# Second layer of a graph network: the turned x kept from the output stage for the stage of the gates

## What was changed

The output stage writes its turned x a second time, into columns 64 to 191 of the group's tiles in the sums, which it has read by then. The gates' stage takes x for its matmuls from there: the VectorE copy of x, its four transpositions and the ScalarE copy back are gone. The turned `out` alternates between two PSUM banks, so that TensorE waits for the copy of two groups before, not of the last group. TensorE's program of this stage is written out group by group, without a loop.

```diff
--- before.py
+++ after.py
@@ -1297,6 +1297,8 @@
                     act.wait_ge(turned, base + b)
                     wait(act, out_psum, base + (b - 2))
                     nc.scalar.copy(xT[0:C1, r], s.bank(TURN + 2)[0:C1, :])
+                    nc.scalar.copy(tiles_of(sums, base + (b - 1))[0:C1, :, C:C + P],
+                                   s.bank(TURN + 2)[0:C1, :].rearrange("p (t n) -> p t n", t=GRP))
                     nc.scalar.copy(aggT0[:, r], s.bank(TURN))
                     nc.scalar.copy(aggT1[:, r], s.bank(TURN + 1)).then_inc(agg_turned, 1)
                 if group_live(base, b, 0):
@@ -1349,8 +1351,10 @@
     y, square = sums[:, :, C:2 * C], sums[:, :, 2 * C:3 * C]
     wk = Carver(s.work)
     Wih, Whh = wk.f32(3 * C)[0:C1, :], wk.f32(4 * C)[0:C1, :]
-    o, x = (wk.f32(2 * GRP * C1).rearrange("p (r t f) -> p r t f", r=2, t=GRP) for _ in range(2))
-    oT, xT = (wk.f32(2 * GRP * P).rearrange("p (r n) -> p r n", r=2) for _ in range(2))
+
+    xT = sums[0:C1, :, C:C + P]
+    o = wk.f32(2 * GRP * C1).rearrange("p (r t f) -> p r t f", r=2, t=GRP)
+    oT = wk.f32(2 * GRP * P).rearrange("p (r n) -> p r n", r=2)
     rz = wk.f32(2 * GRP * 2 * C).rearrange("p (r t f) -> p r t f", r=2, t=GRP)
     new, diff = (wk.f32(2 * GRP * C).rearrange("p (r t f) -> p r t f", r=2, t=GRP) for _ in range(2))
     names = ("loaded", "ones", "inputs_ready", "turned", "turned_back", "gates_psum", "gates_ready", "new_steps",
@@ -1397,8 +1401,7 @@
                 if group_live(base, b, 0):
                     g = base + b
                     wait(dve, turned, g - 1)
-                    v.tensor_copy(o[:, b % 2, :, 0:C], tiles_of(sums, g)[:, :, 0:C])
-                    v.tensor_copy(x[:, b % 2], tiles_of(s.Xv, g)).then_inc(inputs_ready, 1)
+                    v.tensor_copy(o[:, b % 2, :, 0:C], tiles_of(sums, g)[:, :, 0:C]).then_inc(inputs_ready, 1)
                 if group_live(base, b, 4):
                     dve.wait_ge(totalled, q4 + 1)
                     v.tensor_scalar(group_col(total, q4), group_col(total, q4), 1.0 / C, None, ALU.mult).then_inc(averaged, 1)
@@ -1445,8 +1448,7 @@
                     r = b % 2
                     act.wait_ge(turned, base + (b + 1))
                     wait(act, gates_psum, base + (b - 1))
-                    nc.scalar.copy(oT[0:C1, r], s.bank(TURN)[0:C1, :])
-                    nc.scalar.copy(xT[0:C1, r], s.bank(TURN + 1)[0:C1, :]).then_inc(turned_back, 1)
+                    nc.scalar.copy(oT[0:C1, r], s.bank(TURN + r)[0:C1, :]).then_inc(turned_back, 1)
                 if group_live(base, b, 1):
                     q, r = base + (b - 1), (b - 1) % 2
                     act.wait_ge(gates_psum, q + 1)
@@ -1475,19 +1477,19 @@
                 if group_live(base, b, 0):
                     g, r = base + b, b % 2
                     pe.wait_ge(inputs_ready, g + 1)
-                    wait(pe, turned_back, g)
-                    turn_group(nc, s, o[:, r], s.bank(TURN), C1)
-                    turn_group(nc, s, x[:, r], s.bank(TURN + 1), C1).then_inc(turned, 1)
+                    wait(pe, turned_back, g - 1)
+                    turn_group(nc, s, o[:, r], s.bank(TURN + r), C1).then_inc(turned, 1)
                 if group_live(base, b, 1):
                     g, r = base + (b - 1), (b - 1) % 2
                     pe.wait_ge(turned_back, g + 1)
                     wait(pe, new_sum, g - 1)
                     for t in range(GRP):
                         to, at = s.bank(GATES + 2 * r, 2)[:, t * 4 * C:(t + 1) * 4 * C], slice(t * P, (t + 1) * P)
-                        t_.matmul(to, xT[0:C1, r, at], Whh, start=True, stop=False)
+                        t_.matmul(to, xT[:, g * GRP + t, :], Whh, start=True, stop=False)
                         m = t_.matmul(to[:, 0:3 * C], oT[0:C1, r, at], Wih, start=False, stop=True)
                     m.then_inc(gates_psum, 1)
-            pipeline(pe, tick, 1)
+            for g in range(GROUPS + 1):
+                tick(0, g)
 
 
 def pass_scatter(nc, s, A):
```

## What the kernel has to compute

```python
def _L1_gnn_ref(x, ...):
    m = x @ W
    ...
    out = jnp.concatenate([o1, o2, o3], axis=-1)      # agg, and agg scaled by two functions of the degree
    out = jnp.concatenate([m, out], axis=-1) @ Wpost + bpost
    gi = out @ Wih + bih
    gh = x @ Whh + bhh
    ir, iz, i_n = jnp.split(gi, 3, axis=-1)
    hr, hz, h_n = jnp.split(gh, 3, axis=-1)
    r = jax.nn.sigmoid(ir + hr)
    z = jax.nn.sigmoid(iz + hz)
    n = jnp.tanh(i_n + r * h_n)
    return (1.0 - z) * n + z * x
...
x = _layernorm(x + _L1_gnn_ref(x, ...), axis=-1)
```

## Where the time went without the edit

| what | value |
|---|---|
| time of the profiled execution | 9285.46 us, span 9283.7 us |
| mean granted TensorE clock | 0.651 |
| output stage, 4340 to 4380 us | TensorE busy 40.00 of 40 us, clock 1.00 |
| gates' stage, 4500 to 4530 us | TensorE busy 27.87, VectorE 24.64, ScalarE 14.62 of 30 us |
| ScalarE copies of turned x: output stage L1299, gates' stage L1449 | 582 ns and 584 ns mean, 25 of each |
| VectorE copies of o (L1400) and x (L1401) | 283 ns and 289 ns mean, 25 of each |
| matmuls of the gates, L1487 and L1488 | 200 of each, 405 ns and 346 ns mean |

### Its profile

How to read it: one execution, slowest core, us unless ns; L and a number is a source line. 1 busy time by engine, 2 the same in 40 slices (tenths; PEclk the granted TensorE clock), 3 DMA queues, 4 the chain that set the end, 5 groups by cost and what they waited for, 6 DMA issues and landing times. The chain is left out here.

```text
span 9283.7 us, 179558 instructions
## 1 busy us (share of the span) xinstructions
PE 6361.5 (69%) x32196; PEld 5447.0 (59%) x32197; DVE 5864.6 (63%) x18151; ACT 1924.7 (21%) x7270; POOL 6269.9 (68%) x6482
## 2 busy tenths in 40 slices
PE   4544444888999999998644457666678566555567
PEld 4444444666777777777644346666567566544456
DVE  6655555667777777777755667777577644333344
ACT  0000000113444444444211111111123211111111
POOL 7777777746777777772277777777710577777775
PEclk5555555558999999999755555555599555555555
DMA  5111111212222222221121123333233111111121
GB/s 150 27 27 27 27 27 27 54 31 46 53 53 53 53 53 53 53 53 31 38 53 53 50 64 78 79 79 79 67 104 109 33 27 27 27 27 27 27 32 30
DMA packets 592139, 466.64 MB, mean 50 GB/s; under 512 B 270427, under 2 KB 482701, under 8 KB 591789
## 3 DMA queue, kind: packets, MB, share of 16 engines
q0 software_dynamic: 208464, 223.84, 11.8%
q1 hardware_dynamic: 359409, 228.62, 10.4%
q10 hardware_dynamic: 24172, 13.18, 0.5%
HBM read 377.08 MB, written 86.42 MB: 50 GB/s over the span
## 5 line engine op out<-in xcount | busy, mean ns | idle before, releaser
L1597 POOL DMA_INDIRECT scattered<-work x1664 | 1658.3, 997 | 846.5 <-issue 505.1
L1897 POOL DMA_INDIRECT work<-x_saved,work x1564 | 1484.4, 949 | 980.9 <-DMA work<-arena 504.6
L265 POOL DMA_INDIRECT work<-message_table,work x1664 | 1604.1, 964 | 633.4 <-issue 505.9
L571 POOL DMA_INDIRECT work<-in_x_dram,work x1564 | 1495.3, 956 | 487.5 <-issue 474.8
L1941 PE MATMUL psum<-work 128*128 x4680 | 1109.7, 426 | 817.7 <-SPq L1916 720.6
L1941 PEld LDWEIGHTS psum<-work 128*128 128x128 f32 x4680 | 1030.9, 329 | 900.9 <-issue 895.7
L662 PE MATMUL psum<-work 128*128 x3904 | 937.4, 423 | 756.2 <-SPq L469 678.0
L662 PEld LDWEIGHTS psum<-work 128*128 128x128 f32 x3904 | 865.3, 328 | 863.8 <-issue 860.8
L1663 PE MATMUL psum<-X,work 128*128 x3328 | 810.0, 422 | 758.5 <-DVE work L1735 711.8
L2012 DVE TENSOR_SCALAR work<-work,arena 128x128 f32<-128x128 f32 x2340 | 660.3, 358 | 989.6 <-PE psum L1941 810.5
L1663 PEld LDWEIGHTS psum<-X,work 128*128 128x128 f32 x3328 | 734.4, 325 | 883.2 <-issue 880.4
(11 more groups left out here) (336 smaller groups left out, 9795.9 us busy)
## 6 DMA issues: line engine op xcount, KB each, us to landing
work<-reset_rows SPq DMA_DIRECT2D x416, 128.0 KB, 2.9
work<-rel_rows SPq DMA_DIRECT2D x416, 128.0 KB
work<-scattered SPq DMA_DIRECT2D x353, 136.0 KB, 2.1
arena<-scattered SPq DMA_DIRECT2D x232, 136.0 KB
work<-message_table,work POOLq DMA_INDIRECT x1664, 2.5
scattered<-work POOLq DMA_INDIRECT x1664
work<-in_x_dram,work POOLq DMA_INDIRECT x1564, 2.4
work<-x_saved,work POOLq DMA_INDIRECT x1564
```

The lines of the kernel that those rows point to most:

```text
L265: pool.indirect_dma_start(ring_rows(b % RING, i), None, table, bass.IndirectOffsetOnAxis(ap=slots[:, b, i:i + 1], axis=0)).then_inc(landed ...
L571: pool.indirect_dma_start(ring[:, b, i, 0:C], None, A["x"], bass.IndirectOffsetOnAxis(ap=at(i), axis=0)).then_inc(landed[b], 16)
L1597: pool.indirect_dma_start(s.scattered, bass.IndirectOffsetOnAxis(ap=at, axis=0), rows[:, b, i, :], None).then_inc(sent[b], 16)
L1897: pool.indirect_dma_start(ring[:, b, i, :], None, table, bass.IndirectOffsetOnAxis(ap=slots[:, b, i:i + 1], axis=0)).then_inc(landed[b], 16)
```

## Forecast, written ahead of the run

The prediction took a loop over two groups through VectorE's copies, transposes, matmuls and ScalarE functions to bound the gates' stage, and summed 9289 - 10 (gates' stage) + 1 (output stage) to about 9280 us, range 9267 to 9292.

## Timing with the edit

Slower: a run takes 0.55% more time than it did.

The changed kernel takes 9338.91 us (9335.84 to 9344.8), the kernel before 9287.25 us in the same comparison: a ratio of 1.0055 (95% interval 1.0043 to 1.0066), 51.7 us slower.

The account below looks back on a forecast made before the run.

Parts of the forecast that it names:

- The saving at full clock: Gates' stage: half the eight transposes and the copy of x go, 0.7 us in two groups, 0.35 us a group.
- the loop over two groups: Gates' stage: VectorE's copies of o and x, transposes, matmuls, ScalarE functions, VectorE's 0.80 us wait for tanh, next copies.
- the last 16 groups: Gates' stage: some 16 groups at full clock, said to give 6 us.
- the nine before: Gates' stage: nine earlier groups, partly at the lower clock (0.80), perhaps 4 us less what VectorE's other work hides.
- The copy in the output stage: Output stage: added ScalarE copy of about 0.5 us before Relu and Sqrt, costing say 1 us in 25 groups.
- 0.65 us of slack: Output stage: time from Sqrt's end (4385.97) to TensorE's next transposes (4386.62), in which the added copy was to fit.
- The other side: Gates' stage: a TensorE that idles more is not granted its full clock, 9320 us; chance of slower 0.06.
- 2.5 us in each of 16 groups: Gates' stage: cost named for half clock throughout, leading to 9320 us.
- the saving of 10 us: Gates' stage: 6 us from some 16 groups and perhaps 4 us from the nine before, subtracted in the sum.

## Review

### Why the prediction was wrong

**The main cause.** The kernel became 51.7 us slower because TensorE ran the whole stage of the gates at its lower clock, 0.50 (1.2 GHz), where the kernel before had 0.92 on average from the first to the last sigmoid and 1.00 from 4460 to 4530 us. In that stage the gates' matmuls use 65 of the array's 128 rows; the transpositions use all 128, and the change removed half of them. With what was left the clock neither rose nor held. Two runs show it by themselves: with four useless transpositions put back into each group, and all else of the change in place, the kernel took 9281.4 us at clock 1.00; with the gates' matmuls widened to 128 rows by zeros, and no instruction added, it took 9274.96 us at clock 1.00. Four extra matmuls a group over 65 rows left it at 0.50 and 9379.23 us, the same four over 128 rows brought 1.00 and 9291.92 us.

**The saving at full clock: near in sum, with some luck.** The prediction took 0.7 us from the loop over two groups, half of the transpositions and VectorE's copy of x, and so 6 us from the last 16 groups and 4 us from the nine before. With the clock kept, by the widened matmuls, the stage lost 11.5 us (120.0 to 108.5 us between first and last sigmoid), and four groups of the unwidened kernel that ran at full clock after a burst of transpositions took 4.11 us each. But the last 16 groups gave 4.1 us of the 11.5 (4.36 to 4.11 us a group, 0.25 us where 0.35 had been predicted), and the nine before them 7.4 us. In part that is not the saving foreseen: with the widened matmuls the clock also came back sooner after the fourth group, where TensorE waits while VectorE builds lists for the next layer (1.00 from 4442 us on; in the kernel before from 4454 us on).

**The copy in the output stage: right.** ScalarE's second copy of the turned x was to fit in 0.65 us of slack and cost about 1 us in all. It left 0.23 us of slack, and the stage took 1.6 us longer.

**The step that failed: that the clock of the kernel before carries over.** The whole sum was worked out at the clock of the kernel before, "at full clock" for 16 groups and partly at the lower one for nine, as if the clock were a property of the stage and not of the work in it. It put the change's effect on the clock at nothing, and that effect was the main term: the stage took 50.0 us longer at 0.50. The profile of before showed what work was about to change, though not what that would do to the clock: its lines say `65*128` (65 rows of the array) for each of the gates' matmuls and `128*65` for each transposition, and the change removes only the latter.

**The other side was named, with the wrong reason.** The prediction's strongest way to a slower kernel was a lost clock, with a chance of 0.06 for slower, because TensorE would idle more. It idled less: 30.00 of 30 us busy at 0.50, against 28.00 of 30 us at 1.00 before. And in the run with the widened matmuls it idled most, busy for 25.68 of 30 us, and kept 1.00. Busy time told nothing about the clock here. The price, 2.5 us in each of 16 groups, was near: the last 16 took 38.6 us longer (2.4 us each). But the five groups ahead of them paid too, 11.1 us, and the 9320 us named for this case still held the saving of 10 us, which did not come in; 9338.91 us were measured. Up to the fourth sigmoid only 0.3 us were lost: the first three groups fell behind by 4.3 us, and TensorE's wait for VectorE's lists, which comes next, took up 4.0 us of it.

**Two rules beside these runs.** The Trainium skill, "TensorE: Matmul & The Clock Gate", section "What's actually happening", says that the default is the throttled clock, that activity releases it, and that the ratio is set by how busy the engine has been. The profile after shows an engine busy in every stretch from 4450 us to the last groups (30.00 of 30 us from 4500 to 4530 us) and a clock of 0.50 throughout: if busy is read as "not idle", the rule does not hold here, and the measurement decides. The same page of the Trainium skill, section "Part 4: PE-mode transpose", says that the full clock does not engage for transpositions, which do not count as busy in the same way. This case's fp32 transpositions show the opposite: the clock rose from 0.50 to 1.00 within a burst of forty (between 4438 and 4439 us of a burst from 4434.31 to 4440.92 us), and four more of them a group were enough to bring 1.00 back.

What stays open: why the rows count, and how many 128-row instructions it takes beside the 65-row ones, as nothing was tried between four transpositions a group (0.50) and eight (1.00). Only a stage of fp32 work was looked at; other shapes and types were not tried.

### What to carry to other kernels

Before work is taken off TensorE, look at what the work that stays does with the array: in this stage the shapes in the profile's lines (`65*128`, `128*65`), not the busy share, went with the clock. When a stage turns slower after its TensorE work was cut, compare the granted clock of the stage first; matmuls that last twice as long with no idle time ahead of them are the sign. Where a contraction is narrow, padding it to all rows with zeros added no time to the matmuls themselves here (0.60 us a pair at 65 and at 128 rows, both at full clock), kept the clock and turned a loss of 51.7 us into a gain of 13.4 us.

### What the runs showed of the hardware

- TensorE at 100% busy was held at the lower clock for a whole stage: 0.50 in every stretch of the changed kernel from 4415 to 4592 us, with 30.00 of 30 us busy from 4470 to 4500 us and from 4500 to 4530 us; its only wait of more than a microsecond in that time was the one for VectorE's lists (6.81 us).
- The upper clock, once granted, was taken back without a long wait: in the run with one burst of forty transpositions, a pair of matmuls took 0.60 us at 4458.22 us and 0.99 us at 4458.98 us, in the middle of a group. TensorE had been busy for 8.62 and 8.91 us of the two stretches of 10 us, and its longest wait was 1.09 us. With the matmuls widened by zeros it was busy for 25.68 of 30 us, with waits of 1.03 us, and kept 1.00.
- Rows that add only zeros were enough: with the gates' matmuls padded from 65 to 128 rows the stage had 1.00 from 4442 to 4530 us.
- A plain fp32 matmul took twice the time of an fp32 transposition of the same shape (`128*65`, 128 columns), and is recorded as two: with four more matmuls a group over 128 rows, four of them took 0.92 us (4501.92 to 4502.84) and four transpositions 0.44 us (4502.84 to 4503.28), at clock 1.00.
